# A two-layer graph network: gathers tied to thirds of TensorE's pick products, more rows picked by TensorE, comparison numbers in PSUM

## What was changed

Three things. First, one whole pick in each step 19 to 187 of layer 0 (169 picks instead of 126), and 9 and 8 chunks a group in layer 1 instead of 8 and 7 (345 picks instead of 306); in layer 0 the comparison is made one step later relative to its use and stands before VectorE's addition of the bias. Second, the place numbers are copied to PSUM once, and every comparison of places reads them there. Third, TensorE counts a semaphore up at each third of a step's pick products, and GpSimd's single gathers wait: in layer 0 for the window product, the output layer, the two first-layer products and the thirds of the step three pairs back, in layer 1 for the thirds of the step six groups back.

```diff
-                picks.append((select + 1, math.floor(begun - 1.9), select))
+                picks.append((select + 1, math.floor(begun - 1.5), select))
...
+def thirds_of(products):
+
+    n = len(products)
+    return [n * k // 3 - 1 for k in (1, 2, 3)] if n >= 3 else []
...
 def plan_pairs(first, last):
-    for s in range(first, last - 2, 4):
-        for begin, end in ((s, s), (s + 1, s + 1), (s + 2, s + 3)):
-            q, each = len(picks), CHUNKS // (end - begin + 1)
-            for step in range(begin, end + 1):
-                units[step] = [(q, (step - begin) * each + c) for c in range(each)]
-            picks.append((2 * (end + 2) + 1, begin - 1, end + 1))
+    for step in range(first, last):
+        units[step] = [(len(picks), c) for c in range(CHUNKS)]
+        picks.append((2 * (step + 2) + 1, step - 1, step + 1))
...
-PLAN, PRODUCTS = plan([(s, 10 if s < 0 else 8 if s < UNROLL * NORM_ITER else 7) for s in range(-AHEAD, GROUPS)], GROUPS - 1)
+PLAN, PRODUCTS = plan([(s, 10 if s < 0 else 9 if s < UNROLL * NORM_ITER else 8) for s in range(-AHEAD, GROUPS)], GROUPS - 1)
+THIRDS0 = {u[k] for u in PRODUCTS0.values() for k in thirds_of(u)}
+THIRDS = {u[k] for s, u in PRODUCTS.items() if s >= 0 for k in thirds_of(u)}
...
-        ps_m = pb("ps_m", [P, 2, TILES, D])
+        ps_out = pb("ps_out", [P, 2 * TILES * D + CHUNKS])
+        ps_m = ps_out[:, 0:2 * TILES * D].rearrange("p (g t f) -> p g t f", g=2, t=TILES)
+        ps_places = ps_out[0:NP, 2 * TILES * D:]
...
+            def thirds_before(products, step):
+                return sum(len(thirds_of(u)) for s, u in products.items() if 0 <= s < step)
+
+            def in_step(g, k):
+                p = g // 2 - 3
+                if k == 0:
+                    wait_for(pool, S0["awin"], p)
+                elif k == 1:
+                    wait_for(pool, S0["msgp"], 2 * p - 4)
+                elif k < 4:
+                    wait_for(pool, S0["pre"], 2 * p - 4 + k)
+                elif k < 7 and p >= 0 and thirds_of(PRODUCTS0.get(p, ())):
+                    pool.wait_ge(S0["third"], thirds_before(PRODUCTS0, p) + k - 3)
+
+            def in_thirds(g, t):
+                step = g - 6
+                if step >= 0 and t < 3 and thirds_of(PRODUCTS.get(step, ())):
+                    pool.wait_ge(S1["third"], thirds_before(PRODUCTS, step) + t + 1)
+
             def gathers(S, rows_of, read, i):
                 for u in groups_of(i):
                     g = i * UNROLL + u
                     wait_for(pool, S[read], g - RING)
-                    pool.sem_inc(s_passed, 1)
                     for t in range(gathered(S, g)):
+                        if S is S0:
+                            in_step(g, g % 2 * TILES + t)
+                        else:
+                            in_thirds(g, t)
+                        pool.sem_inc(s_passed, 1)
                         gather(edge[:, g % RING, t, D:2 * D], rows_of, src_of(i, u, t), S["rows"][g % RING])
...
                     for part in range(PARTS):
+                        if part:
+                            if (q, c) in (THIRDS0 if S is S0 else THIRDS):
+                                last.then_inc(S["third"], 1)
...
+            link(nc.vector.tensor_copy(ps_places, places_sb[:, :]))
...
             def offset_messages(p):
                 if pair(p):
                     wait_for(dve, S0["msgp"], pair(p)[-1])
+                for q, (_, find, _) in enumerate(PLAN0):
+                    if find == p + 2:
+                        find_places(S0, q)
...
                 offset_messages(p - 2)
-                for q, (_, find, _) in enumerate(PLAN0):
-                    if find == p:
-                        find_places(S0, q)
...
-                                        places_sb[:, :].unsqueeze(2).to_broadcast([NP, CHUNKS, P]), ALU.is_equal).then_inc(S["places"], 1)
+                                        ps_places.unsqueeze(2).to_broadcast([NP, CHUNKS, P]), ALU.is_equal).then_inc(S["places"], 1)
```

More of the change, by code:

```diff
@@ L227, in build @@
         ps_s = [ps_as[0:D, H:H + WIN], ps_as[TALL:TALL + D, H:H + WIN]]
-        ps_m = pb("ps_m", [P, 2, TILES, D])
-        ps_iota = ps_m[:, 0, 0, 0:WIN]
+        ps_out = pb("ps_out", [P, 2 * TILES * D + CHUNKS])
+        ps_m = ps_out[:, 0:2 * TILES * D].rearrange("p (g t f) -> p g t f", g=2, t=TILES)
+        ps_iota = ps_out[:, 0:WIN]
+        ps_places = ps_out[0:NP, 2 * TILES * D:]
         ps_nodes = pb("ps_nodes", [P, GE])
@@ L274, in layer_sems @@
             counts = ("onehot", "awin", "stat", "trans", "edgeT", "pre", "h", "msgp", "sum", "msg", "seg", "acc",
-                      "parts", "zeroed", "places", "ten", "picked", "staged", "nodes",
+                      "parts", "zeroed", "places", "third", "ten", "picked", "staged", "nodes",
                       "resid", "square", "var", "std", "rstd", "norm")
```

## The program it belongs to

```python
def layer0(x, edge_index, edge_attr, W1, b1, W2, b2):
    src, dst = edge_index
    tmp = jnp.concatenate([x[dst], x[src], edge_attr], axis=1)   # 48 + 48 + 32
    h = jax.nn.relu(tmp @ W1 + b1)                               # 128
    msg = h @ W2 + b2                                            # 48
    return jax.ops.segment_sum(msg, dst, num_segments=N_NODES)

def layer1(node_feat, edge_feat, src, dst, eps):
    m = jax.nn.relu(node_feat[src] + edge_feat)
    neigh = jax.ops.segment_sum(m, dst, num_segments=N_NODES)
    return (1.0 + eps[0]) * node_feat + neigh

x = layernorm(x + layer0(x, edge_index, edge_attr_32, W1, b1, W2, b2))
x = layernorm(x + layer1(x, edge_attr_48, src, dst, eps))
```

## Baseline

| | |
|---|---|
| time, median of 3 (lowest to highest) | 3838.26 us (3832.28 to 3841.94) |
| the profiled execution: its time, its span | 3842.02 us, 3840.2 us |
| mean granted TensorE clock | 0.942 |
| PE busy | 3548.2 us (92%), 21170 instructions |
| PEld busy (weight loads) | 2858.1 us (74%) |
| POOL (GpSimd) busy | 2926.9 us (76%), 2700 instructions |
| DVE (VectorE) busy | 2148.2 us (56%) |
| ACT (ScalarE) busy | 678.1 us (18%) |
| chain that ended last | POOL 50%, PE 30%, issue 14%, DMA 4% |
| gathers of layer 0 | 1438, mean 1038 ns |
| gathers of layer 1 | 1258, mean 1140 ns |
| pick matmuls | 8640 |
| one-hot comparisons of places | 432, mean 1482 ns |

### Profiler output for the unedited kernel

One profiled execution on the slowest core, in us unless ns is written; L12 is line 12 of the kernel. 1 busy time (PEld: TensorE's weight loads), 2 busy tenths in 40 slices (PEclk: granted clock), 3 DMA queues, 4 the chain that ended last, 5 costly groups with the idle time before them and its releaser, 6 DMA issues.

```text
span 3840.2 us, 56486 instructions
## 1 busy us (share of the span) xinstructions
PE 3548.2 (92%) x21170; PEld 2858.1 (74%) x21170; DVE 2148.2 (56%) x4283; ACT 678.1 (18%) x1275; POOL 2926.9 (76%) x2700
## 2 busy tenths in 40 slices
PE   5799999999999999999999988999988989899998
PEld 4577777777777777778777777777777777777887
DVE  2344444444444444444347766777676666776676
ACT  2222222222222222222220000000000000001111
POOL 7777777777777777777637777777777777777776
PEclk9799999999999999989879999999999999999998
DMA  5222222222222222222212222222222222222222
GB/s 117 38 39 39 40 39 40 40 39 38 40 39 40 40 38 40 39 37 42 37 36 51 50 49 49 52 49 52 49 49 49 52 49 49 49 53 51 53 58 48
DMA packets 407402, 178.33 MB, mean 46 GB/s; under 512 B 279172, under 2 KB 406290, under 8 KB 407026
## 3 DMA queue, kind: packets, MB, share of 16 engines
q0 software_dynamic: 86272, 66.43, 13.5%
q1 hardware_dynamic: 318738, 107.75, 12.4%
q10 hardware_dynamic: 2114, 0.49, 0.1%
HBM read 169.43 MB, written 5.00 MB: 45 GB/s over the span
## 4 chain that ended last, share of the span: by engine, by line
POOL 50%; PE 30%; issue 14%; DMA 4%; DVE 1%; POOLq 0%; DVEq 0%; ACT 0%; SPq 0%
POOL edge L542 50%; PE ps_early L830 9%; PE ps_m L740 7%; PE ps_h L791 6%; PE ps_t L758 3%; DMA edge<-x,resid_sb 2%; PE ps_as L732 2%; DMA edge<-x_dram,resid_sb 2%; PE ps_as L777 1%; PE ps_nodes L840 1%; POOLq L553 0%; DVE pre L1070 0%; PE ps_early L840 0%; DVE picked L1046 0%; DMA resid_sb<-dst_groups 0%
## 5 line engine op out<-in xcount | busy, mean ns | idle before, releaser
L542 POOL DMA_INDIRECT edge<-x,resid_sb x1438 | 1492.4, 1038 | 460.2 <-issue 418.5
L542 POOL DMA_INDIRECT edge<-x_dram,resid_sb x1258 | 1434.3, 1140 | 437.1 <-issue 377.0
L830 PE MATMUL ps_h<-x_parts,at_place 125*128 125x480 f32 x3080 | 727.9, 392 | 4.6 <-DVE x_parts L1127 4.6
L830 PE MATMUL ps_t<-x_parts,at_place 125*128 125x480 f32 x3040 | 730.2, 396 | 0.0
L830 PEld LDWEIGHTS ps_h<-x_parts,at_place 125*128 125x128 f32 x3080 | 589.5, 194 | 102.7 <-DVE x_parts L1127 4.8
L830 PE MATMUL ps_early<-x_parts,at_place 125*128 125x480 f32 x2520 | 658.1, 413 | 0.0
L830 PEld LDWEIGHTS ps_t<-x_parts,at_place 125*128 125x128 f32 x3040 | 585.0, 195 | 97.6
L1037 DVE TENSOR_TENSOR at_place<-place_row,places_sb 125x1280 fp32r<-125x1280 f32 x432 | 640.1, 1482 | 1.2 <-DMA place_row<-rows_dram 1.0
L830 PEld LDWEIGHTS ps_early<-x_parts,at_place 125*128 125x128 f32 x2520 | 482.7, 192 | 159.0 <-issue 92.3
L732 PE MATMUL ps_as<-edge,msg 128*48 128x48 f32 x6256 | 366.1, 216 | 165.7 <-ACT msg L660 161.3
L732 PEld LDWEIGHTS ps_as<-edge,msg 128*48 128x48 f32 x6256 | 297.8, 127 | 276.7 <-ACT msg L660 179.8
(11 more groups left out here) (63 smaller groups left out, 1806.6 us busy)
## 6 DMA issues: line engine op xcount, KB each, us to landing
e_sb<-e SPq DMA_DIRECT2D x196, 192.0 KB, 2.4
place_row<-rows_dram SPq DMA_DIRECT2D x432, 62.5 KB
edge<-e SPq DMA_DIRECT2D x196, 128.0 KB, 3.3
edge<-x,resid_sb POOLq DMA_INDIRECT x1438
edge<-x_dram,resid_sb POOLq DMA_INDIRECT x1258, 2.5
x_win<-xT SPq DMA_DIRECT2D x391, 9.0 KB
acc<-xT SPq DMA_DIRECT2D x10, 234.4 KB, 9.2
feats<-x SPq DMA_DIRECT2D x10, 234.4 KB
```

Source lines behind the costliest of these rows:

```text
L542: pool.indirect_dma_start(out=cols, out_offset=None, in_=rows_of, in_offset=bass.IndirectOffsetOnAxis(ap=index, axis=0)).then_inc(done, 16)
L830: last = nc.tensor.matmul(banks[q % len(banks)], lhsT=at_place[:, q % PLACED, c, :], rhs=x1_parts[:, c, part, :], start=(c == 0 and part = ...
```

## Timing with the edit

The kernel now needs 0.68% more time.

The changed kernel takes 3860.76 us (median of 10 runs, 3854.02 to 3864.85) against 3833.71 us before (10 runs, 3822.81 to 3844.16): ratio 1.0068, 95% interval [1.0055, 1.0081]. It is slower by 27 us, where 60 us less was forecast. The two profiled executions differ by less, spans of 3840.2 and 3855.7 us, so stages read from the traces add up to 15.5 us.

A forecast was written before the change was run, and what follows sets the result against it. The prediction took TensorE to bound layer 0, and layer 1 too once PSUM freed GpSimd, which bound it before. Its terms, +37 - 63 - 34 = -60 us, gave 3778 us, range 3735 to 3835.

The forecast's parts named there:

- With the numbers in PSUM, VectorE no longer holds GpSimd up: Layer 1: comparison numbers in PSUM remove about 1 us per pick; a gather costs about 1.27 us, 3.9 us a group.
- In layer 0 TensorE is the path, so a whole pick in each step costs 0.22 us a step, +37 us: Layer 0, 169 steps: TensorE sets the pace; steps go from 9.85 to about 10.07 us, +37 us.
- The same 0.22 us in the last 26 steps of layer 0 with picks: End of layer 0: priced like all 169 steps, 0.22 us more each, within the +37 us.
- Layer 1, the first 316 groups: Layer 1: two matmuls more a group, TensorE setting the pace; 4.45 us against 4.65, -63 us.
- Layer 1, the last 75 groups: End of layer 1: 14 to 16 matmuls a group, about 4.2 us with the output work, -34 us.
- The other side: Layer 1 gains nothing if PSUM doesn't free GpSimd or message waits stay: 4.9 us a group, near 3950 us; slower 0.09.

## Review

### Why the prediction was wrong

The main cause of the measured outcome is the extra picks: 43 in layer 0 and 39 in layer 1, each 20 matmuls, put on a TensorE that had hardly any time free once the gathers were cheap. With the comparison numbers in PSUM and the picks left as they were, the kernel took 3500.9 us, 0.9149 of the time before [0.9124, 0.9173], and TensorE was busy 99% of the time in the steady part of either layer. With all the extra picks on top, and no waits of the gathers on TensorE's steps, it took 3848.9 us. So the numbers in PSUM bring 8.5% (with the comparison at its new place in VectorE's step in layer 0) and the picks take all of it back: +197 us in layer 0 (1889.8 to 2086.8) and +154 us in layer 1 (1606.4 to 1760.5), 351 us in all. That is close to what they hold of work: a pick of 20 matmuls takes 4.4 us of a busy TensorE, 82 of them 361 us. The waits add at most about 10 us.

Point by point:

- *With the numbers in PSUM, VectorE no longer holds GpSimd up.* Right. A gather of layer 1 fell from 1140 to 952 ns. Two kernels with all the extra picks and no gather waits, which differ only in where the numbers lie, have it at 1173 ns (SBUF) and 950 (PSUM), and their times are 3915.6 and 3848.9 us. The Trainium skill, GPSIMD Engine Reference, section Specifications, says that GpSimd shares its SBUF interfaces with VectorE and that VectorE instructions with two SBUF inputs contend with it. The traces agree: a gather beside a comparison with both inputs in SBUF took 1.93 us, a free one 0.94, and one beside a comparison that reads PSUM 0.94.
- *In layer 0 TensorE is the path, so a whole pick in each step costs 0.22 us a step, +37 us.* This is the step that failed most; layer 0 ended 90.7 us later. Over most of layer 0 the path before was GpSimd: 29 gathers of 1.36 us with their gaps make 39.4 us in four steps, the same 9.85 us a step. By TensorE's own work the old pattern is about 9.0 us a step (an estimate: two steps of 10.07 us and two with ten matmuls of 0.22 us less). So 0.22 us was the difference to steps that GpSimd had held back, and it held only where GpSimd had: +34.2 us up to the first node product, the block of TensorE work that brings a piece of the summed messages into the layout with one node per partition (1623.5 to 1657.7).
- *The same 0.22 us in the last 26 steps of layer 0 with picks.* Wrong, and here most of the time was lost. Each second step ends with a node product there, and TensorE had set the pace already (busy 300 of 300 us from 1600 to 1900 before), so five more pick matmuls a step cost their full 1.1 us: 26 us over the 24 steps between the first and the thirteenth node product, of 44.8 us lost there (280.0 to 324.8 us). The other 18 us are the remainder, and I put them down to the clock: from 3 to 12 us behind the start of each of the thirteen products the granted clock was 0.84 or less every time in the changed kernel, and before it was 0.62 or less nine times and 1.00 four times. Four more falls at the 4.6 us that one costs would be 18 us, an estimate. It goes with the picks: with the numbers in PSUM and the old picks the clock stayed at 1.00 five times of thirteen. Why the fuller steps bring the clock down more often stays open. The last 11.6 us came after the thirteenth product; 5.0 of them are a pick that only the changed kernel has there, the rest was not taken apart.
- *Layer 1, the first 316 groups: 4.45 us instead of 4.65, -63 us.* Right in what sets the pace, and somewhat better in size: 4.38 us a group between 2200 and 3400 us, and 82.7 us less up to the first node product of layer 1.
- *Layer 1, the last 75 groups: 4.2 us, -34 us.* Wrong: from the first node product on it took 7.6 us more than before. Between 3500 and 3800 us the changed kernel's trace has 62 groups and the one before 64, 4.8 against 4.7 us. The node product, 2.4 us in every fourth group, was counted at about 0.2 us a group; it takes 0.6, and the granted clock is 0.95 there.
- *The other side.* The way to a loss that was named (PSUM has no effect, or the waits for messages stay) did not come. The loss needed neither: in the traces the two long steady parts came to +34.2 and -82.7 us, better together than forecast, and the two ends with node products, about 56 and 8 us more, turned the sum to +15.5 us.

What the forecast never asked was what each part does alone. The rows for it were there: 29 gathers of 1.25 us are 36.3 us in four steps of layer 0, which is 9.1 us a step, less than the 10.07 us of a step with a whole pick. It counted the gathers' new speed as making them harmless in layer 0, and not as a gain that the picks would give away.

### What to carry to other kernels

When one part of a change takes a hold off the engine on the path, redo the balance before adding work to the next engine. A pick costs 4.4 us of TensorE and spares GpSimd one gather. In layer 1, with a gather and its gap at 1.45 us, the 39 added picks brought 6 us; with cheap gathers of 1.25 us they cost 154 us. Whether fewer picks than before would pay with the cheap gathers was not tried. Price each part alone, and price added work by stage, by the engine that sets the pace in that stage, not by a mean over steps with different limits. If two measures serve the same end (fewer gathers, cheaper gathers), measure one without the other.

### What the runs showed of the hardware

- The granted clock fell to half (1.2 GHz) behind a block of ten instructions with moving operands of 48 x 48, 2.4 us, without PE being idle ahead of it: the output layer behind it took 3.65 instead of 1.99 us, and 4.6 us were lost behind such a block, with 0.59 granted over the 12.4 us. With two instructions in the block the clock stayed at 1.00 from 1700 to 1900 us. The Trainium skill, TensorE: Matmul & The Clock Gate, section What's actually happening, has the clock follow how busy TensorE has been recently. The runs agree so far as taking eight of the ten small products out kept the clock up; but the profile shows TensorE busy without a gap ahead of the fall, so its busy time alone does not foretell it.
- The comparison took 1482 ns with both inputs in SBUF and with one in PSUM: the place of the input changes nothing for VectorE itself and 0.2 us for each of GpSimd's gathers of layer 1, as a mean.
